# y's last chunk on 128 rows, six y added on VectorE, and a new order of statistics, projection and reciprocal

### What does this kernel compute?

```python
x = x + attention(layernorm(x))          # gated linear attention
x = x + ffn(layernorm(x))
x = x + ssm(layernorm(x))                # width-4 convolution, Win, scan over time, Wout
x = x + ffn(layernorm(x))                # the same weights again

def fp4_quant_dequant(x):                # blocks of 16 on the last axis
    scale = max(max(abs(xb)) / 6.0, 1e-12)
    idx = searchsorted(_MID, abs(xb / scale))
    return _GRID[idx] * sign(xb) * scale # grid 0, .5, 1, 1.5, 2, 3, 4, 6

def fp4_linear(x, w): return einsum("bsk,nk->bsn", fp4_quant_dequant(x), fp4_quant_dequant(w))
def ffn(x): return fp4_linear(silu(fp4_linear(x, w_gate)) * fp4_linear(x, w_up), w_down)
```

### What was edited?

The last chunk of y's contraction (64 of 704 columns) is multiplied on all 128 rows; the columns beyond 704 of the down weights are zero in place of a copy. The first six y are written back by VectorE, which adds the residual, and TensorE leaves out the identity product for them. VectorE's head statistics stand behind the first rounding step, their aggregate behind the second, and the reciprocal between the two factor products. ScalarE takes the magnitude ahead of y, and the Taylor term later. TensorE's projection stands behind the next step's y, and the low products of y ahead of it where no x is left to transpose. The counts of idle products are new.

```diff
@@ -237,9 +237,7 @@
                 broadcast(self.blocks(self.scale, j)[:, i * per_row:(i + 1) * per_row].unsqueeze(2), [P, per_row, QBLOCK]),
                 ALU.mult, ALU.mult)
         if j == 2:
-            last.then_inc(self.rounded, 1)
-            dve.wait_ge(self.rounded, 2 * j + 3)
-            last = nc.vector.tensor_copy(self.down[:, :, k:], self.down[:, :, k - self.again:k])
+            last = nc.vector.memset(self.down[:, :, k:], 0.0)
         last.then_inc(self.quantized, 1)
 
     def turn_rounds(self):
@@ -1088,10 +1085,14 @@
     scan_step, gated_ready, pair_done, pair_added = (
         sem("scan_step"), sem("gated_ready"), sem("pair_done"), sem("pair_added"))
 
-    PARTS_IDLE = {3: 8, 4: 4, 5: 3, 10: 4, 11: 3, 12: 2, 16: 16, 17: 8, 18: 10, 21: 8, 22: 20, 23: 16, 24: 12, 25: 9, 27: 5,
-                  35: 12, 36: 12, 37: 12}
-    GATE_IDLE = {1: 18, 2: 7, 3: 6}
-    NORM_IDLE = {}
+    VECTOR_ADDS = 6
+
+    def added_on_vector(n):
+
+        return n < VECTOR_ADDS
+
+    PARTS_IDLE = {3: 10, 5: 5, 6: 7, 17: 10, 25: 8, 26: 3, 35: 8, 36: 20, 37: 20}
+    GATE_IDLE = {1: 18, 2: 7, 3: 6, 20: 16, 21: 5, 22: 5, 23: 6, 24: 4}
 
     span = (-3, turns + Y_BEHIND - 1)
     CLEARED = 6
@@ -1260,6 +1261,11 @@
                                         start=j == 0, stop=j == len(passes) - 1)
             return last
 
+        def low_products(hT):
+            for c in range(HSIDE):
+                last = nc.tensor.matmul(y_ps, hT[:, c], downT_low[:, c], start=False, stop=c == HSIDE - 1)
+            last.then_inc(y_done, 1)
+
         def feed_forward(k):
             x, h = k - 2, k - Y_BEHIND
             if x == 0:
@@ -1275,10 +1281,14 @@
                 wait_some(pe, y_added, through(h - 1))
                 hT = hT_two[(through(h) - 1) % 2]
                 for o in range(2):
-                    for c in range(whole):
+                    for c in range(HSIDE):
                         nc.tensor.matmul(y_ps, hT[:, o * HSIDE + c], downT[:, c], start=o + c == 0, stop=False)
-                    nc.tensor.matmul(y_ps, hT[0:rest, o * HSIDE + whole], downT[0:rest, whole], start=False, stop=False)
-                nc.tensor.matmul(y_ps, ident_y, tile(h), start=False, stop=False)
+                if not added_on_vector(h):
+                    nc.tensor.matmul(y_ps, ident_y, tile(h), start=False, stop=False)
+                if not live(x):
+                    low_products(hT)
+            state_space_project(k - 1)
+            state_space_pair(k)
             idle_products(nc, zeros, idle_ps, PARTS_IDLE.get(x, 0))
             if live(x):
                 pe.wait_ge(parts_ready, 2 * slots_through(x))
@@ -1286,10 +1296,8 @@
                 wait_some(pe, xT_ready, through(x - 1))
                 wait_some(pe, s_normT_ready, heads_before(k))
                 transpose_x(x)
-            if live(h):
-                for c in range(whole):
-                    nc.tensor.matmul(y_ps, hT[:, c], downT_low[:, c], start=False, stop=False)
-                nc.tensor.matmul(y_ps, hT[0:rest, whole], downT_low[0:rest, whole], start=False, stop=True).then_inc(y_done, 1)
+            if live(h) and live(x):
+                low_products(hT)
             if live(x):
 
                 if x == 1:
@@ -1305,11 +1313,8 @@
                 project(x, upT, up_ps, 0, edge).then_inc(gate_done, 1)
                 project(x, upT, up_ps, edge, inter).then_inc(up_done, 1)
             else:
-                idle_products(nc, zeros, idle_ps, NORM_IDLE.get(x, 0))
                 state_space_transpose(k)
             state_space_bias(k)
-            state_space_project(k)
-            state_space_pair(k + 1)
 
         def state_space_pair(k):
             if k in PAIR_STEP:
@@ -1383,15 +1388,15 @@
                 act.wait_ge(xT_done, through(n))
                 wait_some(act, up_done, through(n - 2))
                 nc.scalar.activation(xT[:, p], xT_ps[:, 0:2 * DC], ACT.Identity).then_inc(xT_ready, 1)
-            n = k - Y_BEHIND
-            if live(n):
-                act.wait_ge(y_done, through(n))
-                nc.scalar.activation(tile(n), y_ps, ACT.Identity, scale=units[:, 2:3]).then_inc(y_added, 1)
             if slot_live(k - 1):
                 wait_some(act, rounded, slots_through(k - 2))
                 for i, (_, cols) in enumerate(slot_pieces(k - 1)):
                     act.wait_ge(t_ready, pieces_through(k - 2) + i + 1)
                     nc.scalar.activation(magic[:, cols], t_all[:, 1 - p, cols], ACT.Abs, scale=MAGIC).then_inc(magic_ready, 1)
+            n = k - Y_BEHIND
+            if live(n) and not added_on_vector(n):
+                act.wait_ge(y_done, through(n))
+                nc.scalar.activation(tile(n), y_ps, ACT.Identity, scale=units[:, 2:3]).then_inc(y_added, 1)
             state_space_projections(k)
             state_space_evict(k)
             if k + 3 < tiles:
@@ -1420,6 +1425,7 @@
                 wait_some(act, summed, slots_through(k - 1))
                 nc.scalar.activation(t_all[:, 1 - p, inter:W], tile(n), ACT.Identity, bias=shift[:, 1 - p:2 - p],
                                      scale=rstd[:, 1 - p:2 - p]).then_inc(norm_ready, 1)
+            state_space_taylor(k)
             state_space_logarithms(k)
             if k + 3 >= tiles:
                 row_sums(k + 3)
@@ -1486,6 +1492,9 @@
 
                 wait_some(act, gated_ready, u)
                 nc.scalar.activation(decay, soft, ACT.Exp, scale=a_neg[:], bias=decay_bias[:]).then_inc(decay_ready, 1)
+
+        def state_space_taylor(k):
+            if k in SOFT_STEP:
                 nc.scalar.activation(taylor, soft, ACT.Square, scale=square_scale[:], bias=square_bias[:]).then_inc(taylor_ready, 1)
 
         def state_space_evict(k):
@@ -1587,6 +1596,11 @@
                 wait_some(dve, split_ready, slots_through(k - 2))
                 nc.vector.tensor_reduce(scale[:, p, s], by_block(t[:, cols]), AX_X, ALU.max,
                                         apply_absolute_value=True).then_inc(peaks, 1)
+            n = k - Y_BEHIND
+            if live(n) and added_on_vector(n):
+                dve.wait_ge(y_done, through(n))
+                nc.vector.scalar_tensor_tensor(tile(n), y_ps, units[:, 2:3], tile(n),
+                                               ALU.mult, ALU.add).then_inc(y_added, 1)
             if k in SOFT_STEP:
                 u = SOFT_STEP.index(k)
                 dve.wait_ge(log_ready, u + 1)
@@ -1600,20 +1614,15 @@
             scan_inputs(k)
             scan(k)
             i = head_tile(k, 0)
-            if i is not None:
-                dve.wait_ge(y_added, i + 1)
-                wait_some(dve, s_stats, i)
-                nc.vector.bn_stats(s_bn[:], x_tile(i)).then_inc(s_bn_ready, 1)
             if late:
                 dve.wait_ge(magic_ready, pieces_through(k - 1))
                 wait_some(dve, rounded, slots_through(k - 2))
                 nc.vector.scalar_tensor_tensor(total[:, past], magic[:, past], MAGIC, before[:, past],
                                                ALU.max, ALU.add).then_inc(summed, 1)
             if i is not None:
-                dve.wait_ge(s_bn_ready, i + 1)
-                wait_some(dve, s_rstd_ready, i - 1)
-                wait_some(dve, s_norm_ready, i - 1)
-                nc.vector.bn_aggr(s_mv[:, i % 2], s_bn[:]).then_inc(s_stats, 1)
+                dve.wait_ge(y_added, i + 1)
+                wait_some(dve, s_stats, i)
+                nc.vector.bn_stats(s_bn[:], x_tile(i)).then_inc(s_bn_ready, 1)
             if k in PAIR_STEP:
                 j = PAIR_STEP.index(k)
                 dve.wait_ge(pair_done, j + 1)
@@ -1624,20 +1633,27 @@
                 wait_some(dve, parts_ready, 2 * slots_through(k - 2))
                 nc.vector.scalar_tensor_tensor(on_grid[:, past], magic[:, past], MAGIC, total[:, past], ALU.max,
                                                ALU.subtract).then_inc(rounded, 1)
+            if i is not None:
+                dve.wait_ge(s_bn_ready, i + 1)
+                wait_some(dve, s_rstd_ready, i - 1)
+                wait_some(dve, s_norm_ready, i - 1)
+                nc.vector.bn_aggr(s_mv[:, i % 2], s_bn[:]).then_inc(s_stats, 1)
             if late:
                 dve.wait_ge(rounded, slots_through(k - 1))
-                dve.wait_ge(split_ready, slots_through(k - 1))
                 wait_some(dve, xT_done, through(k - 3))
                 if live(k - 3 - H_BEHIND):
                     hT_wait(dve, k - 3 - H_BEHIND)
                 shape = [P, past_s.stop - past_s.start, QBLOCK // 2, 2]
-                for side, factor in ((0, high), (1, low)):
-                    nc.vector.tensor_tensor(by_pair(parts[:, r, side, past]), by_pair(on_grid[:, past]),
-                                            broadcast(factor[:, r, past_s].unsqueeze(2), shape), ALU.mult).then_inc(parts_ready, 1)
+                nc.vector.tensor_tensor(by_pair(parts[:, r, 0, past]), by_pair(on_grid[:, past]),
```

(8 more changed lines are left out.)

### What does the profiler show before the change?

One profiled execution on the slowest core, in us unless ns is written; L12 is line 12 of the kernel. 1 busy time (PEld: TensorE's weight loads), 2 busy tenths in 40 slices (PEclk: granted clock), 3 DMA queues, 4 the chain that ended last, 5 costly groups with the idle time before them and its releaser, 6 DMA issues.

```text
span 466.2 us, 9116 instructions; the slowest of 8 cores (458.2 to 466.2 us)
## 1 busy us (share of the span) xinstructions
PE 407.6 (87%) x3256; PEld 268.2 (58%) x3256; DVE 345.3 (74%) x669; ACT 247.7 (53%) x588; POOL 200.5 (43%) x308
## 2 busy tenths in 40 slices
PE   0847888898666999999999999887999999999976
PEld 0432655656554655577676766555666656666643
DVE  1189779787768797988679966836766988998840
ACT  2412235453368565775597466667557566664320
POOL 2332426343335574676646533633224425564210
PEclk9956778887555788999999999999999999999987
DMA  5860000000000011313211211310032323333322
GB/s 107 193 186 1 0 3 1 3 2 1 2 0 0 2 34 35 68 36 52 53 35 34 63 40 36 36 34 1 0 38 50 75 58 71 68 79 90 91 59 55
DMA packets 60815, 20.92 MB, mean 45 GB/s; under 512 B 53073, under 2 KB 60514, under 8 KB 60770
## 3 DMA queue, kind: packets, MB, share of 16 engines
q1 hardware_dynamic: 60770, 20.34, 20.9%
HBM read 5.64 MB, written 2.10 MB: 17 GB/s over the span
## 4 chain that ended last, share of the span: by engine, by line
PE 53%; ACT 2%; issue 2%; DVE 1%; DMA 1%; POOL 1%; SPq 0%; ACTq 0%; DVEq 0%
PE banks L1259 20%; PE banks L1279 8%; PE banks L1351 6%; PE banks L1281 4%; PE banks L318 4%; PE banks L1291 3%; PE banks L1280 3%; PE banks L1322 2%; PE banks L1253 1%; PE banks L1292 1%; PE banks L1333 1%; DMA f_hT<-f_parts 1%; ACT f_xT L1385 0%; ACT L1409 0%; SPq L1173 0%
## 5 line engine op out<-in xcount | busy, mean ns | idle before, releaser
L1206 POOL TENSOR_TENSOR f_t<-f_t,f_inverse 128x256 f32<-128x256 f32 (+1 forms) x64 | 64.3, 1022 | 89.8 <-DVE f_inverse L1640 89.6
L1259 PE MATMUL banks<-gateT,f_xT 128*128 128x192 f16 (+1 forms) x384 | 68.9, 327 | 5.1 <-ACT f_xT L1385 5.1
L1259 PE MATMUL banks<-upT,f_xT 128*128 128x512 f16 (+1 forms) x384 | 64.9, 321 | 0.0
L1610 DVE SCALAR_TENSOR_TENSOR f_total<-f_magic,f_t 128x960 f32<-128x960 f32 (+2 forms) x38 | 39.3, 1035 | 24.9 <-ACT f_magic L1394 24.8
L1259 PEld LDWEIGHTS banks<-gateT,f_xT 128*128 128x128 f16 x384 | 34.4, 101 | 31.4 <-ACT f_xT L1385 6.9
L1385 ACT ACTIVATE f_xT<-banks 128x512 f16<-128x512 f16 x32 | 19.0, 595 | 55.1 <-PE banks L1253 55.1
L1259 PEld LDWEIGHTS banks<-upT,f_xT 128*128 128x128 f16 x384 | 35.7, 101 | 15.8 <-issue 2.5
L1588 DVE TENSOR_REDUCE f_scale<-f_t 128x60 f32<-128x960 f32 (+2 forms) x38 | 37.6, 989 | 4.1 <-ACT f_t L1421 1.5
L1409 ACT ACTIVATE f_silu<-banks,units 128x704 f32<-128x704 f32 x32 | 27.1, 847 | 23.1 <-PE banks L1259 22.5
L1625 DVE SCALAR_TENSOR_TENSOR f_on_grid<-f_magic,f_total 128x960 f16<-128x960 f32 (+2 forms) x38 | 38.0, 1000 | 0.6
L1394 ACT ACTIVATE f_magic<-f_t 128x256 f32<-128x256 f32 (+1 forms) x64 | 35.4, 593 | 1.2 <-POOL f_t L1206 1.2
(11 more groups left out here) (201 smaller groups left out, 877.7 us busy)
## 6 DMA issues: line engine op xcount, KB each, us to landing
x_res<-L_attn_a_x SPq DMA_DIRECT2D x4, 512.0 KB, 9.8
out<-x_res SPq DMA_DIRECT2D x8, 256.0 KB, 2.2
w_rows<-L_ffn_w_down SPq DMA_DIRECT2D x1, 704.0 KB, 13.6
w_rows<-L_ffn_w_gate SPq DMA_DIRECT2D x1, 640.0 KB, 10.8
w_rows<-L_ffn_w_up SPq DMA_DIRECT2D x1, 640.0 KB, 11.2
f_hT<-f_parts SPq DMA_TRANSPOSE x32, 2.7
w_magic<-f_parts SPq DMA_TRANSPOSE x32, 2.8
w_qkg<-L_attn_a_Wq SPq DMA_DIRECT2D x1, 128.0 KB, 3.8
```

The lines of the kernel that those rows point to most:

```text
L1206: nc.gpsimd.tensor_tensor(t, t, broadcast(inverse[:, blocks].unsqueeze(2), [P, blocks.stop - blocks.start, QBLOCK]), ALU.mult).then_inc(t_ ...
L1259: last = nc.tensor.matmul(out[:, first:end], xT[:, n % 2, c], w[:, side, wc, first:end], start=j == 0, stop=j == len(passes) - 1)
L1610: nc.vector.scalar_tensor_tensor(total[:, past], magic[:, past], MAGIC, before[:, past], ALU.max, ALU.add).then_inc(summed, 1)
```

### What were the times without the change?

| | |
|---|---|
| time before, median of 3 | 465.0 us (464.98 to 470.26) |
| profiled execution, its own time | 468.03 us |
| its slowest core's span (core 2) | 466.2 us |
| spans of the 8 cores | 458.2 to 466.2 us |
| mean granted TensorE clock of the cores | 0.886 to 0.903 |
| TensorE matmul busy | 407.6 us (87%) |
| VectorE busy | 345.3 us (74%) |
| ScalarE busy | 247.7 us (53%) |
| GpSimd busy | 200.5 us (43%) |

### What was predicted before the run?

TensorE was taken to bound the kernel from 205 to 290 us, with VectorE taking over in the second feed-forward. Terms of 6, 2, 4 and 2 us summed to 14 us, giving 451 us, range 444 to 459.

### What happened to the run time?

Run time went down by 7.1%.

The changed kernel took 434.38 us, median of 4 runs (433.76 to 434.74), beside 466.85 us for the kernel before (464.98 to 470.26). The ratio is 0.9288, 95% interval 0.9221 to 0.9354: 7.1% faster. The forecast was 451 us with a range down to 444. Some executions of every kernel show a lower granted clock and take longer; the ratios leave them out, while each median and range in us is over all executions.

A forecast was written before the change was run, and what follows sets the result against it.

The forecast's parts named there:

- 6 us for the rows: From 205 to 290 us: products on 128 rows save 0.6 us per step, 6 us over ten steps.
- 2 for the six y without an identity product: First six y: the 0.63 us residual product goes; four full steps give perhaps 0.4 us each net, sum 2 us.
- 4 was forecast for the steps of that pass: Second feed-forward, 390 to 440 us: VectorE takes over, leaving 0.3 us per step; some thirteen steps, 4 us.
- the early reciprocal: Second feed-forward: cuts the GpSimd and magnitude round by one product of 0.65 us, ending VectorE's 0.2 us wait.
- between the two halves and in the fill: Between the halves and in the fill: 37 fewer idle products at 0.11 us and the moved projection give 2 us.
- The way to the other side: First steps: late VectorE makes TensorE wait 0.6 us each; thinner filling costs clock from 290 to 345 us: 464 us.

### Why was the prediction wrong?

The direction was right, and the time was missed by 17 us: 451 forecast, 434.38 measured, outside 444 to 459. In what follows the executions are cut at ScalarE's copy of each tile's transposed x: full steps are tile 6 to 15 of the first pass and 5 to 15 of the second, the gap lies between the passes, the second fill is tile 0 to 5 of the second pass, and the last stretch is the drain.

**The main cause of the gain is two things, not one.** First, the last chunk of y on 128 rows in place of 64: put back on 64 rows, the changed kernel took 443.27 us, 8.9 us more. Second, where y stands against the idle products and the magnitude, together with the counts of idle products: with ScalarE's write of y again ahead of the magnitude, the low products again behind the idle ones, and the old counts, it took 451.61 us, 17.2 us more. The two don't add up exactly, since both limit the full steps of the second pass, but they cover most of the 32 us. Whole executions scatter by their clock ahead of the pipeline, so the sums from tile 6 of the first pass to the end say it better: 33.2 us less than before, of which the rows give back 10.2 and the orders with the counts 19.6. In tile 5 to 15 of the second pass the two would give back 3.9 and 2.1, of 3.8 in all.

Part of both is clock. On the slowest core the granted clock of the kernel before is 0.96 in the second fill, and it falls again in the last stretch. Cores of the same execution whose clock stays at 1.00 take 44.7 us in the second fill, not 46.4, and cores without slow products at the end take 28.4 us there, not 31.1. So some 4.4 us of the gain on the slowest core are clock that no longer falls. Just before it fell in the second fill, TensorE had waited 2.52 us for ScalarE's copy of the transposed x of tile 1. The changed kernel has sixteen idle products in that wait and 0.73 us of idle time left; its clock there is 1.00 on all eight cores. The filling doesn't decide it alone: with the old counts of idle products alone the clock fell there on one core of eight, with the old orders too on all eight.

**The sum for the full steps of the first pass came out near, in part by luck.** The forecast gave 6 us for the rows and 2 for the six y without an identity product. The nine steps from tile 6 to 15 became 7.3 us shorter, of which the run with 64 rows gives back 4.3 and the old counts of idle products 1.4. The rest, some 1.3 us (4 steps at 0.4 had been forecast), fits three steps without the identity product: they take 7.94 us where the next four take 8.35 to 8.57. No run put that product back alone. So the rows were put too high and 1.4 us of idle products made up for it. What the rows save per step was put at 0.6 us and measured 0.46 to 0.51 (8.89 against 8.38 us, 6.92 against 6.46).

**VectorE became full in the second pass, as forecast.** TensorE's step had been put at 6.3 us without the short rows and VectorE's own operations at 6.6, with a gain of 0.3 us per step; the step is 6.46 us, 0.46 less, and they sum to 6.47 us with no listed idle time between. TensorE has only 0.03 us idle in that step, so the two are at their limit within 0.05 us. Three of VectorE's operations changed their length: the scaling of the peaks took 0.28 us (0.45 before), the low factor product 0.59 (0.65) and h 0.94 (0.85); why was not looked into. Tile 5 to 15 went from 73.5 to 69.7 us, 3.8 where 4 was forecast for the steps of that pass; but that was thirteen steps at 0.3 us, and only the seven from tile 8 to 15 are such steps (6.92 us before), and they gave 0.35 to 0.51 each, so this sum too is near partly by luck. That VectorE runs without a wait needs the magnitude ahead of y: with only y put first, VectorE waits 0.28 us per step and the step is 6.63 us. The forecast credited the early reciprocal with this; it wasn't tried alone, and with it in place the wait still came back.

**The step that failed is the term for "between the two halves and in the fill", 2 us, with nothing at all for the drain.** These stretches gave 22.1 us: the gap 35.2 to 28.0, the second fill (tile 0 to 5) 46.4 to 38.4, the last stretch 31.1 to 24.2. The forecast counted the idle products taken away, 37 at 0.11 us, and asked nothing of where they stood. By the two tables 24 fewer stand in the gap and 23 fewer in the second fill, but 12 more in the drain, which got shorter all the same. In the kernel before, twelve of them stood between the high and the low products of y in each of three drain steps, ScalarE wrote y before it took the magnitude of the next h, and VectorE waited 3.14 us for that magnitude in one such step. So filling work on TensorE, which seemed free, was on the round of the whole pipeline. ScalarE's waits for y of 20.9 us in the last 30 us were in the same trace, and the forecast makes no use of them. In the second fill the idle products stood ahead of the transposes: the old counts alone bring back 5.2 of its 8.0 us, and 1.7 of them are the clock. With the clock's 4.4 us taken off, the three stretches still gave 17.7 us, where the forecast had 2.

**Neither half of the second cause shows its worth alone.** With ScalarE's write of y ahead of the magnitude again, and nothing else put back, the kernel took 435.59 us. With the low products behind the idle ones too, but the few idle products of the new counts, it took 438.54, and with the old counts alone 441.63. All three together took 451.61. In the gap they give 1.0 (both orders), 0.7 (counts) and 4.2 us (all), each at a granted clock of 1.00.

**The projection behind the next y brought nothing by itself.** Put back to the end of its own step, with the new orders and counts kept, the kernel took 434.27 us, and no stretch from tile 6 of the first pass on changed by more than 0.1 us. The forecast had it in the 2 us. With the old orders and counts it was not tried. There it could count: in the gap of the kernel before TensorE stands idle 1.15 us ahead of a projection that the next y has to wait for.

**The way to the other side didn't happen.** It was that VectorE, carrying y, makes TensorE wait 0.6 us in each first step and the thinner filling costs clock. The first of the full steps are the shortest of them, 7.94 us. On the slowest core the granted clock in the changed kernel is 1.00 from 190 us to the end; on three other cores it falls in the gap, to 0.94 over its length, behind two waits of TensorE for h of about 1 us each, and the gap takes 29.7 us there in place of 28.0. Whether the thinner filling did that stays open: in the execution with the projection moved back, with the same counts, the clock holds in the gap on all eight cores. The clock fell late in the kernel before, to a mean of 0.65 between 454 and 460 us on the slowest core, behind a wait of 2.22 us of TensorE for a transfer of h: the twelve idle products there took 2.65 us, where the twelve before them took 1.49, so part of that time was at 1.2 GHz and the rest at 2.4. Over the cores of that execution the last stretch took 28.4 to 32.4 us; with the change it takes 24.1 to 24.2 on all eight.

Left open: with the 17.2 us of the orders and counts and the 8.9 us of the rows, some 5 us remain of the medians; by stretches it is 5.6 us, after what the two share in the second pass is taken off, and the clock is in both sums. Executions of one kernel scatter by 1 us (the changed kernel) to 16. The later statistics, the moved reciprocal, the later Taylor term and the six y on VectorE weren't undone one by one. The gap too isn't wholly explained: 35.2 us before, and with orders and counts undone 32.2 on the cores whose clock holds. The short rows are worth 0.5 of the 3.0 us; the place of the projection, not undone together with the orders, is the nearest candidate for the rest.

### What carries over to other kernels?

Where a tuned pipeline is judged by its full steps, its fill, gap and drain are judged separately: cut the trace at one mark per tile and sum each stretch. Here idle filling was free only behind the operation whose result everyone waits for and ahead of a wait that existed anyway (five products filled a wait of 0.69 us); ahead of it, twenty products cost their whole 2.3 us. In an engine that runs its list in order, put the operation that feeds the next round ahead of the one that waits for a far result, and test such orders together, since one alone may hide the other.

### What did the runs show of the hardware?

A 64-row product in a run of 128-row ones of the same width costs some 0.2 us more than its neighbours at 0.109 each: it starts 0.1 us late, and what stands behind it starts 0.1 us late again. Its weight load starts together with its own product, behind 0.21 us of idle time, and not ahead of it. The load itself isn't longer, 0.09 us for 64 rows and 0.10 for 128 (0.59 us for six). The Trainium skill's page "TensorE: Matmul & The Clock Gate", section "LDWEIGHTS (loading the stationary operand)", says that the time of a load follows its columns and not its rows; the trace agrees. The same page, section "Step-by-step: what each phase is for", says that the queue pulls a weight load ahead of running products when the row groups don't conflict or the load goes to the background buffer. In these traces the loads of 128 rows behind each other run ahead (by 0.1 to 0.2 us at the start of a group); those of 64 rows don't, and neither does the first 128-row load behind one, as at 211.76 and 211.77 us for load and product in the kernel before. That the row groups are the reason was not tested.

The f32 identity product of 128 x 256 (two records in the trace) took 0.63 us behind a 64-row product and 0.43 behind a 128-row one.

The stretches from tile 6 of the first pass on agree over cores to some tenths where the granted clock holds at 1.00, and are 1.7 us or more longer where it falls; the part before them depends on the clock throughout. In the profiled execution with the projection moved back, core 0 (mean granted clock 0.955) reached tile 0 at 137.5 us and core 5 (0.887) at 149.6, and their spans are 418.2 and 431.7 us: 12.1 of the 13.5 us lie ahead of the first tile's mark. That is why the sums above go by stretches.
